# Attention scores of a fused vision and text network: contraction over the own head's 64 rows in place of all 128

**Profiler page.** The page is one execution under the profiler, slowest core; times in us unless marked ns, Lnnn a source line. Parts: engine busy times, 40 slices in busy tenths (PEclk is TensorE's granted clock), DMA queues, the critical chain, the costliest instruction groups (busy, mean ns, idle before and its releaser), DMA issues.

```text
span 682.8 us, 10276 instructions
## 1 busy us (share of the span) xinstructions
PE 599.0 (88%) x3576; PEld 529.4 (78%) x3576; DVE 466.6 (68%) x976; ACT 294.2 (43%) x559; POOL 191.7 (28%) x258
## 2 busy tenths in 40 slices
PE   4897886797879888679999999995699999999997
PEld 4766574566667767679999999963586899999996
DVE  0384845357565584658778777688647977889995
ACT  0263643223477765365434544424233444554430
POOL 2001002000466755000000000020015988890820
PEclk9999997688599997899999999997559999999998
DMA  8980000900329201102222221102000222202000
GB/s 286 335 286 1 1 1 8 317 1 21 85 61 188 73 1 49 34 3 80 81 84 81 81 74 49 38 1 81 1 1 0 82 83 82 82 0 81 0 0 30
DMA packets 33910, 48.48 MB, mean 71 GB/s; under 512 B 3570, under 2 KB 25436, under 8 KB 33728
## 3 DMA queue, kind: packets, MB, share of 16 engines
q1 hardware_dynamic: 32092, 46.62, 23.2%
q10 hardware_dynamic: 1748, 1.38, 0.7%
q0 software_dynamic: 32, 0.01, 0.0%
HBM read 45.43 MB, written 3.61 MB: 72 GB/s over the span
## 4 chain that ended last, share of the span: by engine, by line
PE 67%; DVE 19%; ACT 6%; issue 3%; POOL 3%; DMA 2%; SPq 1%; DVEq 0%; ACTq 0%; POOLq 0%
PE P L783 23%; PE P L745 20%; PE P L1939 2%; DMA patches<-in_patches 2%; DVE yn L297 2%; PE P L1816 2%; PE P L1859 2%; DVE stats L281 2%; PE P L754 1%; POOL rstd L309 1%; PE P L1747 1%; PE P L1947 1%; POOL pt_lo L964 1%; PE P L1969 1%; PE P L1741 1%
## 5 line engine op out<-in xcount | busy, mean ns | idle before, releaser
L783 PE MATMUL P<-w_parts,hid_hi 128*128 128x384 f32 (+1 forms) x576 | 167.1, 357 | 4.7 <-DVE hid_lo L660 3.9
L522 ACT ACTIVATE gelus<-P,b1now 128x333 f32<-128x333 f32 x192 | 99.2, 538 | 99.3 <-PE P L745 80.8
L783 PE MATMUL P<-w_parts,hid_lo 128*128 128x192 f32 (+1 forms) x576 | 132.0, 257 | 0.0
L309 POOL TENSOR_TENSOR rstd<-varr,neghalf 128x3 f32<-128x3 f32 (+1 forms) x22 | 17.4, 790 | 373.3 <-DVE varr L287 373.2
L783 PEld LDWEIGHTS P<-w_parts,hid_hi 128*128 128x128 f32 (+1 forms) x576 | 97.5, 178 | 10.4 <-DVE hid_lo L660 4.4
L783 PEld LDWEIGHTS P<-w_parts,hid_lo 128*128 128x128 f32 (+1 forms) x576 | 102.2, 179 | 2.0
L660 DVE TENSOR_TENSOR hid_lo<-gelus,hid_hi 128x666 fp32r<-128x666 f32 x96 | 86.7, 903 | 3.3
L679 DVE SCALAR_TENSOR_TENSOR sums<-P,cw,sums 128x384 f32<-128x384 f32 (+1 forms) x96 | 55.9, 609 | 26.5 <-PE P L783 26.4
L964 POOL TENSOR_TENSOR pt_lo<-pt,pt_hi 128x668 fp32r<-128x668 f32 (+1 forms) x36 | 59.5, 1653 | 37.9 <-ACT pt_hi L1125 37.7
L658 DVE CAST hid_hi<-gelus 128x666 fp32r<-128x666 f32 x96 | 55.3, 576 | 19.9 <-ACT gelus L522 17.2
L745 PE MATMUL P<-x_hi,w1a_hi 128*128 128x334 f32 x192 | 62.9, 328 | 3.0 <-ACT gelus L522 2.2
(11 more groups left out here) (309 smaller groups left out, 1123.8 us busy)
## 6 DMA issues: line engine op xcount, KB each, us to landing
raw<-in_w SPq DMA_DIRECT2D x16, 576.0 KB, 5.7
raw<-in_w SPq DMA_DIRECT2D x16, 384.0 KB, 3.5
raw<-in_w SPq DMA_DIRECT2D x32, 192.0 KB, 4.5
k_group<-k_start SPq DMA_DIRECT2D x3, 1002.0 KB, 6.9
patches<-in_patches SPq DMA_DIRECT2D x2, 1280.0 KB, 12.3
vst<-v_start SPq DMA_DIRECT2D x1, 2304.0 KB, 8.4
wqkv<-in_qkv_w SPq DMA_DIRECT2D x1, 1536.0 KB, 13.2
patches<-in_patches SPq DMA_DIRECT2D x1, 1024.0 KB, 10.0
```

Source lines behind the costliest of these rows:

```text
L309: nc.gpsimd.tensor_tensor(rstd[:, t], varr[:, t], neghalf[:, t], ALU.pow).then_inc(s("ln_rstd"), 1)
L522: nc.scalar.activation(gelus[:, c // 2, c % 2, 0:N], P[:, (6 * b + c) % 4, 0:N], ACT.Gelu if moe == 0 else ACT.Gelu_apprx_tanh, bias=b1now ...
L783: last = mm(P[0:r, output_bank(e, par, 3 * b + j), 0:n_cols], hid[b][:, c, tok], w2_parts[par][:, c, :, :].rearrange("p z c -> p (z c)")[: ...
```

**Timings so far.**

| | before |
|---|---|
| time, median of three runs | 691.11 us |
| time of the profiled execution | 684.61 us |
| its span | 682.8 us |
| mean granted TensorE clock | 0.92 |
| TensorE matmul busy | 599.0 us (88%), 3576 matmuls |
| DVE busy | 466.6 us (68%) |
| ScalarE (ACT) busy | 294.2 us (43%) |
| GpSimd (POOL) busy | 191.7 us (28%) |

**Task.**

```python
qkv = h @ qkv_w.T
qkv = qkv.reshape(b, n, 3, HEADS, hd).transpose(2, 0, 3, 1, 4)      # HEADS = 12, hd = 16
q, k, v = (qkv[0], qkv[1], qkv[2])
attn = jax.nn.softmax(jnp.einsum('bhnd,bhmd->bhnm', q, k) * scale, axis=-1)
a = jnp.einsum('bhnm,bhmd->bhnd', attn, v)
```

**Patch.** Each score product takes only the 64 partitions of its own head, from the weights' tile and from the streamed tile: head 0 partitions 0 to 63, head 1 partitions 64 to 127. The outputs, their PSUM banks, the order of instructions, their number and their semaphores stay. The other half of each key tile, all zero, is no longer read by these products.

```diff
@@ scores(n)
                 r = ROWS[t]
                 for z in range(2):
-                    last = mm(P[0:r, score_bank(n) + z, 0:NP], q_tile(u)[:, t * 128:t * 128 + r], k_tile(u, z), start=True, stop=True)
+                    own = slice(64 * z, 64 * z + 64)
+                    last = mm(P[0:r, score_bank(n) + z, 0:NP], q_tile(u)[own, t * 128:t * 128 + r], k_tile(u, z)[own], start=True, stop=True)
                 last.then_inc(s("att_scores"), 1)
@@ scores_turned(n)
                 for z in range(2):
-                    last = mm(P[0:r, KEYS + z, 0:NP], k_tile(u, z)[:, j * 128:j * 128 + r], q_tile(u), start=True, stop=True)
+                    own = slice(64 * z, 64 * z + 64)
+                    last = mm(P[0:r, KEYS + z, 0:NP], k_tile(u, z)[own, j * 128:j * 128 + r], q_tile(u)[own], start=True, stop=True)
                 last.then_inc(s("att_scoresT"), 1)
```

**Outcome.** The change made the kernel slower: 701.71 us, the median of four runs (698.45 to 710.38), against 690.44 us before (686.85 to 692.73). The forecast was 687.0 us in a range of 680 to 695.

What follows compares the result with a forecast made beforehand. It took a loop through TensorE, ScalarE, GpSimd and TensorE again to bound the attention, with no engine full. Half of the pairs' 12.5 us, 6.2 us, less a third left 4 us: 691 becomes 687.0 us, range 680 to 695.

Steps and rivals of the forecast that it cites:

- The two halves run at once: Score and turned-score pairs: both products expected to run at once in separate array halves; if not, the time stays 691 us.
- The overlap saves half of the pairs' share in the chain of waits: Attention scores and turned scores: hiding each pair's second product saves 6.2 of 12.5 us, cut by a third to 4.
- Nothing is added: Score products: same instructions, 334 columns streamed and own weights loaded each; the forecast sum holds only a saving of 4 us.
- The way to slower: Attention: clock falls from 1.00 to 0.50 for some 20 us, adding about 8 us to 687, for 695; slower: chance 0.17.
- The reason given: Attention: TensorE idles more between the shorter pairs, so its clock falls from 1.00 to 0.50.

**Why the prediction was wrong.**

The main cause of the slower time is TensorE's clock. In the attention it was granted 0.87 of full speed before and 0.72 after, which is about 31 and 73 us at 1.2 GHz, and the attention grew from 117.6 to 130.2 us, while all behind it kept its clock of 0.94 and its length within 1.5 us. What brings the clock down in the first place is that the score products work with half of the array's rows. Two comparisons show it. With both score products of a pair over partitions 0 to 63 the kernel took 723.6 us, and with the same data over all 128 partitions, of which 64 held zero keys, 690.9 us; the clock in the attention was 0.63 and 0.86. And when each pair of the changed kernel was issued twice, TensorE worked to the same times as in the kernel of 723.6 us, with the same changes between 64 and 128 rows, but with both halves of its rows: the clock in the attention was 0.85, and the kernel took 697.23 us.

Step by step:

- **The two halves run at once: right.** A pair of turned scores took 0.46 us of records before and 0.31 after.
- **The overlap saves half of the pairs' share in the chain of waits, 6.2 us, of which 4 are left after a third is taken off for other engines: wrong.** At full clock a unit of the attention takes 5.49 us before and after; one that also turns outputs takes 6.71 and 6.83. With one product of each pair left out altogether, over all 128 rows, the two take 5.50 and 6.41 us. The chain of waits named the score products with 10% of the stage, but a share of the chain is only a bound: in the unit of 5.49 us ScalarE waits for the weighted sum behind its own `ao` copy and for GpSimd's `pt_lo`, and TensorE's wait for `ao` grew from 0.54 to 0.73 us. At full clock nothing was left of the 4 us.
- **Nothing is added: wrong.** The sum has no term for going from 128 rows to 64 and back. At each such change the next weight load starts only when the earlier products end: 0.16 to 0.21 us without a load, at full clock, where before loads overlapped the products ahead of them. From the start of the scores to the second pair of weighted sums a step went only from 0.93 to 0.87 us by it, and one with the turning of the maxima in between grew from 1.33 to 1.53 us. The kernel before already showed the gap, 0.22 to 0.23 us at each change of its value products between 128 and 64 rows. This is the likely source of the 0.12 us by which the longer unit grew. As the main cause it is ruled out: the changed kernel with every pair issued twice has as many such changes and took 697.23 us, not more than 701.71.
- **The way to slower, about 20 us more at 1.2 GHz that cost 8 us, because TensorE idles more: named, but mis-sized and with the smaller of two reasons.** The stretch was about 42 us (73 less 31), and the attention grew by 12.6 us, 0.30 us for each of them, where the prediction had 0.40. In a single unit in which TensorE never waited, 9.51 us at half clock replaced 5.82 at full, 0.39 us lost for each; 42 us at that price would be an estimated 16 us, so not all of the stage pays it in full. The reason given has a part: with one product per pair over all 128 rows, which takes work from TensorE and has no half-row score product, the clock in the attention was 0.76 and the kernel took 692.67 us, 0.7% slower than before. But with half rows and as many products in a row as before it was 0.63.

The Trainium skill ("TensorE: Matmul & The Clock Gate", "Part 1: The HAM clock gate (the "warmup" mystery)") says that activity of the array releases the throttle and that its lack brings it back. The runs agree, and show that here score products over 64 rows held the clock less well than over 128: 0.63 against 0.86 at equal order and number.

The profiled execution of before was among the faster ones, so the two spans differ by 18.0 us where the medians differ by 11.3; the stage's lengths above are of the profiled executions. How much of the change's 42 us is due to half rows and how much to freed time is not separated, since both are in it at once.

**What to carry to other kernels.**

A kernel whose TensorE stage sits between the two clock levels can pay for the work that it takes out of the array: here neither packing two products side by side nor leaving half of them out made it faster. Before packing, read the granted clock of the stage: where it is well under 1.00 with other engines in the loop, the freed time may come back as half clock. Read a unit's period at full clock with what its engines wait for, before a share of the chain is booked as a saving. And look for a place in the trace where the row count already changes between products: it shows what each change costs.

**What was not expected of the hardware.**

- Rows that hold only zero keys counted for the clock: with them the attention ran at a clock of 0.86, without them at 0.63, and the kernel took 690.9 and 723.6 us.
- Two kernels in which TensorE kept the same times at full clock, 1.17 and 1.18 us for the same four groups of products, ran the attention at a clock of 0.63 and 0.85, by whether one half of the rows worked in the score products or both.
- Leaving out 72 of 3576 matmuls (3504 were issued) made the kernel 0.7% slower, at a median clock of 0.896 against 0.912 before.
- The same kernel's runs differ by the clock they are granted: before, 681.88 us came with 0.926 and 694.23 us with 0.908.
